# One load for a whole tile of x, from the fifth tile on, in place of two

## The chip, the cores and the metric

The kernel runs on one core of a Trainium2 chip. The metric is the device time of one execution in microseconds (us), the median over several runs. A run that the hardware profiler recorded gives the trace. Its span runs from the first to the last instruction, and the run's own time is a little longer than that. All times in the text without another word are microseconds from the start of the span.

## The reference

An autoencoder's forward pass in float32: `h = sigmoid(x @ w + b)` and `y = sigmoid(h @ w.T)`, with x of 1024 x 10202, w of 10202 x 32, b of 32 values and y of 1024 x 10202. x is nearly all zeros, but it comes in and is multiplied as a dense matrix.

```python
h = jax.nn.sigmoid(x @ w + b)
y_pred = jax.nn.sigmoid(h @ w.T)
```

## The kernel before, in words

The 1,024 rows are cut into 8 tiles of 128 rows, numbered 0 to 7, and the 10,202 columns into 5 chunks of 2,048 (the last one overlaps the fourth). `x_sb` and `y_sb` have two halves each, one for even and one for odd tiles, so tile t + 2 goes where tile t was.

TensorE does four things. It turns a chunk of x (L388): 16 transposes of 128 x 128, in 4 rounds of 4, each round into one bank of PSUM; the semaphore `round_turned` counts the rounds, 20 a tile. VectorE copies each round to `turned` (L313). TensorE then adds it into the hidden sums with the weights (L395). A small product adds up four partial sums (L403, `add_quarters`), and ScalarE makes the hidden layer out of it (L270). Last, TensorE decodes a chunk (L414), and ScalarE takes two sigmoids of it into `y_sb` (L257).

The order on TensorE is written out in `chunk_step` and the loop that calls it. In tile t's step for chunk c it turns chunk c of tile t, adds chunk c - 1, and then decodes chunk c - 1 of tile t - 1. At chunk 0 it turns chunk 0 of tile t, adds the last chunk of tile t - 1 and decodes the last chunk of tile t - 2. At chunk 1 `add_quarters(t - 1)` stands ahead of the turning.

Loads of x are issued on SP's queue, one behind the other. Tiles 0 and 1 come in pieces of their own. From tile 2 on (`tile_step` in the block of SP) a tile comes in two parts, given by `MOVES = [0, 3]`: chunks 0 to 2, 24,576 bytes a row, 3.15 MB; and chunks 3 and 4, 16,232 bytes a row, 2.08 MB. The first part of tile t + 2 is issued when chunks 0 to 2 of tile t are turned, the second when all 20 rounds are. TensorE waits for the first part at chunk 0 and for the second at chunk 3 (`turn`, the semaphores `x_loaded`).

Stores of y go out on ScalarE's queue in the same two parts (`store`, L234): the first part of tile t after its fourth chunk's first sigmoid, the second after the next tile's first. Tile 3 is an exception: half of its second part goes out on GpSimd's queue, in rows of 8,040 bytes, and the other half on ScalarE's, in rows of 8,192 bytes. Ahead of its sigmoids of tile t ScalarE waits until the same part of tile t - 2 has been stored (`stored`).

Of the kernel before, what the change touches and what calls it, by code (L numbers as in the profile page):

```python
# [5 lines left out]
def rec_autoencoder(nc: bass.Bass, x: bass.AP, w: bass.AP, b: bass.AP, y: bass.AP):  # L6
# [15 lines left out]
    ROWS, V = x.shape  # L22
# [3 lines left out]
    TILES = ROWS // P  # L26
    BLOCKS = -(-V // P)
    ROUND = 4
    ROUNDS = BLOCKS // ROUND
    CHUNK_ROUNDS = 4  # L30
# [9 lines left out]
    MOVES = [0, 3]  # L40
# [15 lines left out]
    x_tiles = x.rearrange("(t p) v -> t p v", p=P)  # L56
    y_tiles = y.rearrange("(t p) v -> t p v", p=P)

    def chunk_cols(c):

        start = min(c * CHUNK, V - CHUNK)
        return slice(start, start + CHUNK)

    def move_cols(k):

        return slice(MOVES[k] * CHUNK, V if k + 1 == len(MOVES) else MOVES[k + 1] * CHUNK)

    def move_stop(k):

        return CHUNKS if k + 1 == len(MOVES) else MOVES[k + 1]  # L70

    ctx = ExitStack()
    with ctx:
        def sb(name, shape, dt=f32):
            return ctx.enter_context(nc.sbuf_tensor(name, shape, dt))
# [4 lines left out]
        def sem(name):  # L80
            return ctx.enter_context(nc.semaphore(name))

        x_sb = sb("x_sb", [P, 2, CHUNKS * CHUNK])
# [33 lines left out]
        x_loaded = [sem(f"x_loaded{i}") for i in range(2 * len(MOVES))]  # L117
        round_turned = sem("round_turned")
# [20 lines left out]
        def early(t):  # L139

            return isinstance(t, int) and t == 0
# [7 lines left out]
        @block.sync  # L149
        def _(sp):  # L150
            def load(t, parity, k):
                cols = move_cols(k)
                sp.dma_start(x_sb[:, parity, cols], x_tiles[t, :, cols]).then_inc(x_loaded[parity * len(MOVES) + k], 16)

            def load_first(c):
                cols = slice(c * CHUNK, min(V, (c + 1) * CHUNK))
                sp.dma_start(x_sb[:, 0, cols], x_tiles[0, :, cols]).then_inc(x_first[c], 16)  # L157

            def tile_step(t, parity):
                for k in range(len(MOVES)):  # L160
                    sp.wait_ge(round_turned, ROUNDS * t + move_stop(k) * CHUNK_ROUNDS)
                    load(t + 2, parity, k)

            load_first(0)
            load_first(1)
            sp.dma_start(w_part[:, 0:W_FIRST, :], w_rows[:, 0:W_FIRST, :]).then_inc(w_loaded, 16)  # L166
            load_first(2)
            sp.dma_start(w_part[:, W_FIRST:, :], w_rows[:, W_FIRST:, :]).then_inc(w_more_loaded, 16)  # L168
            sp.dma_start(w_sb[:, CHUNKS - 1, :, :].rearrange("p m d -> p (m d)"), w_end_rows  # L169
                         ).then_inc(w_end_loaded, 16)  # L170
            load_first(3)
            load_first(4)
            for k, chunks in enumerate(SECOND):
                cols = slice(chunks.start * CHUNK, min(V, chunks.stop * CHUNK))
                sp.dma_start(x_sb[:, 1, cols], x_tiles[1, :, cols]).then_inc(x_second[k], 16)
            with sp.Fori(0, (TILES - 2) // 2) as i:
                for e in range(2):
                    tile_step(2 * i + e, e)
            for each in stored:
                sp.wait_ge(each, 16 * TILES // 2)  # L180
            sp.wait_ge(wide_stored, 16)
            sp.wait_ge(rest_stored, 16)
            sp.wait_ge(moved_ahead, 16)
            sp.wait_ge(moved_between, 16)
# [174 lines left out]
        def _(pe):  # L359
            def wait_copied(t, r):  # L360
                if early(t) and r % 2:
                    pe.wait_ge(round_copied_act, r // 2 + 1)
                else:
                    pe.wait_ge(round_copied, copies_done(t, r))

            def turn(t, parity, use, c, started):

                if early(t):
                    pe.wait_ge(x_first[c], 16)
                elif isinstance(t, int) and t == 1:  # L370
                    for k, chunks in enumerate(SECOND):
                        if c == chunks.start:
                            pe.wait_ge(x_second[k], 16)
                elif c in MOVES:
                    pe.wait_ge(x_loaded[parity * len(MOVES) + MOVES.index(c)], 16 * use)
                blocks = x_sb[:, parity, chunk_cols(c)].rearrange("r (p m) -> r m p", p=P)
                for r in range(c * CHUNK_ROUNDS, (c + 1) * CHUNK_ROUNDS):
                    bank = turn_ps[r % TURN_BANKS]

                    if r >= TURN_BANKS:  # L380
                        wait_copied(t, r - TURN_BANKS)
                    elif started and r < 2:
                        wait_copied(t - 1, ROUNDS + r - 2)
                    elif started:
                        wait_copied(t - 1, ROUNDS - TURN_BANKS)
                    for j in range(ROUND):
                        m = r % CHUNK_ROUNDS * ROUND + j
                        ins = nc.tensor.transpose(bank[:, j * P:(j + 1) * P], blocks[:, m, :], ident[:, :])  # L388
                    ins.then_inc(round_turned, 1)
# [28 lines left out]
            def chunk_step(t, parity, use, c, decodes_late):  # L418
                if c == 1:
                    add_quarters(t - 1)  # L420
                turn(t, parity, use, c, True)
                if c == 0:
                    add(t - 1, 1 - parity, CHUNKS - 1)
                    if decodes_late:
                        decode(t - 2, parity, CHUNKS - 1, False)
                elif c == 1:

                    pe.wait_ge(h_ready, t)
                    add(t, parity, 0)
                else:  # L430
                    add(t, parity, c - 1)
# [5 lines left out]
            for c in range(CHUNKS):  # L437
                turn(0, 0, None, c, False)
                if c == 1:
                    pe.wait_ge(w_loaded, 16)  # L440
                if c == W_FIRST + 1:
                    pe.wait_ge(w_more_loaded, 16)
                if c >= 1:
                    add(0, 0, c - 1)
# [8 lines left out]
            with pe.Fori(0, (TILES - 2) // 2) as i:  # L453
                for e in range(2):
                    t = 2 * i + 2 + e
# [36 lines left out]
```

## Time and profile before

| | |
|---|---|
| median of 3 runs | 208.31 us (208.30 to 209.09) |
| profiled execution, its own time | 207.06 us |
| its span | 205.3 us |
| granted TensorE clock over the span | 0.96 |
| TensorE matmul busy | 176.5 us, 86% |
| VectorE, ScalarE busy | 101.5 and 86.6 us |
| moved by DMA | 85.06 MB, 414 GB/s over the span |
| largest waits of TensorE's matmuls | 4.0 us for x, 2.4 us for sigmoids |

Busy time of an engine is a sum over its instructions, and a busy engine need not be the one that the end waits for. The two queues that matter here are q1, SP's (loads), and q10, ScalarE's (stores); q0 is GpSimd's.

### The profile page before, as it was taken

To read this page: it belongs to the slowest core of one execution; us is meant where nothing else is said; L and a number is where in the kernel's file an instruction comes from. 1 tells how busy PE (TensorE), PEld (TensorE's weight loads), DVE (VectorE), ACT (ScalarE), POOL (GpSimd) and SP (SyncE) were. 2 spreads that over 40 slices of the span, in tenths; PEclk is the share of its full clock that TensorE was granted. 3 is DMA by queue.
4 is the path that set the end of the run, shared out by engine and by line. 5 is a ranking of instruction groups with operands and counts; after the bars stand their busy time and mean duration, and the time that the engine had idled before them with its cause. 6 is when DMAs were issued, how large, how long until landed. Compare 5 with 4: busy or idle time off the path is not lost.

```text
span 205.3 us, 5431 instructions
## 1 busy us (share of the span) xinstructions
PE 176.5 (86%) x2272; PEld 128.2 (62%) x2272; DVE 101.5 (49%) x166; ACT 86.6 (42%) x100; POOL 4.7 (2%) x16
## 2 busy tenths in 40 slices
PE   6887899999999999999999999999989999664000
PEld 6776786677776777767777677776667776310000
DVE  0475775456654566654666546665446665000000
ACT  2332203454533464335543445443453643599000
POOL 5000000000000000000001100000000000000000
PEclk9999999999999999999999999999999999999555
DMA  6999999999999999999999999999999999999993
GB/s 222 420 415 418 443 436 436 400 457 377 420 426 430 433 445 414 425 422 447 420 426 436 427 438 426 422 418 450 437 438 410 427 445 405 443 424 425 432 409 130
DMA packets 6148, 85.06 MB, mean 414 GB/s; under 512 B 760, under 2 KB 760, under 8 KB 1656
## 3 DMA queue, kind: packets, MB, share of 16 engines
q1 hardware_dynamic: 3568, 43.10, 50.0%
q10 hardware_dynamic: 2312, 40.76, 46.5%
q0 software_dynamic: 256, 1.03, 1.2%
q8 instruction: 9, 0.15, 0.3%
q14 instruction: 3, 0.02, 0.0%
HBM read 43.10 MB, written 41.79 MB: 414 GB/s over the span
## 4 chain that ended last, share of the span: by engine, by line
PE 59%; DMA 23%; ACT 5%; SPq 2%; issue 1%; DVE 1%; DVEq 0%; ACTq 0%
PE work_ps L388 30%; DMA x_sb<-in_r_x_dram 23%; PE logit_ps L414 14%; PE work_ps L395 13%; ACT y_sb L257 5%; PE work_ps L403 1%; SPq L157 1%; DVE w_cols L324 0%; DVE turned L313 0%; SPq L169 0%; SPq L168 0%; SPq L166 0%; ACT h_sb L270 0%; DVE w_sb L347 0%; DVE quarters L319 0%
## 5 line engine op out<-in xcount | busy, mean ns | idle before, releaser
L313 DVE COPY turned<-work_ps 128x512 f32<-128x512 f32 x150 | 93.9, 684 | 72.0 <-PE work_ps L388 71.9
L257 ACT ACTIVATE y_sb<-logit_ps 128x1024 f32<-128x1024 f32 x74 | 71.8, 1025 | 63.6 <-PE logit_ps L414 63.6
L388 PEld LDWEIGHTS work_ps<-ident,x_sb 128*128 128x128 f32 x640 | 78.1, 195 | 30.8 <-issue 21.3
L388 PE MATMUL work_ps<-ident,x_sb 128*128 128x128 f32 x640 | 88.9, 288 | 4.8 <-DMA x_sb<-in_r_x_dram 4.0
L414 PE MATMUL logit_ps<-w_cols,h_sb 32*128 32x512 f32 x296 | 42.2, 640 | 2.4 <-ACT y_sb L257 2.4
L395 PE MATMUL work_ps<-turned,w_sb 128*32 128x128 f32 x1280 | 43.2, 276 | 0.0
L395 PEld LDWEIGHTS work_ps<-turned,w_sb 128*32 128x32 f32 x1280 | 32.5, 109 | 5.5 <-issue 0.8
L414 PEld LDWEIGHTS logit_ps<-w_cols,h_sb 32*128 32x128 f32 x296 | 11.6, 182 | 11.1 <-issue 6.7
L270 ACT ACTIVATE h_sb<-work_ps,bias 128x128 f32<-128x128 f32 x8 | 2.9, 368 | 24.2 <-PE work_ps L403 24.2
L242 ACT COPY turned<-work_ps 128x512 f32<-128x512 f32 x10 | 5.9, 587 | 12.9 <-PE work_ps L388 12.9
L403 PEld LDWEIGHTS work_ps<-quarters,same_d 128*128 128x128 f32 x16 | 2.4, 188 | 6.0 <-DVE quarters L319 5.2
L257 ACT ACTIVATE y_sb<-work_ps 128x1024 f32<-128x1024 f32 x6 | 6.0, 1089 | 0.0
L414 PE MATMUL work_ps<-w_cols,h_sb 32*128 32x512 f32 x24 | 3.4, 638 | 1.9 <-ACT y_sb L257 1.4
L324 DVE STREAM_TRANSPOSE w_cols<-w_sb 128x512 f32<-128x512 f32 x5 | 4.9, 1035 | 0.0
L436 PE MATMUL work_ps<-ident 128*128 128x128 f32 x16 | 3.5, 408 | 1.5 <-POOL ident L205 1.5
L403 PE MATMUL work_ps<-quarters,same_d 128*128 128x128 f32 x16 | 3.9, 326 | 0.4 <-DVE quarters L319 0.4
L436 PEld LDWEIGHTS work_ps<-ident 128*128 128x128 f32 x16 | 3.2, 224 | 1.5 <-POOL ident L205 1.5
L201 POOL DMA_DIRECT2D out_dram<-y_sb x2 | 1.3, 672 | 107.4 <-ACT y_sb L257 107.4
L319 DVE COPY quarters<-work_ps 128x128 f32<-128x128 f32 x8 | 2.3, 292 | 2.8 <-PE work_ps L395 2.1
L414 PEld LDWEIGHTS work_ps<-w_cols,h_sb 32*128 32x128 f32 x24 | 1.0, 182 | 3.7 <-ACT y_sb L257 3.0
L286 ACT ACT_TABLE_LOAD x1 | 1.3, 1283 | 2.7 <-issue 2.7
L197 POOL DMA_DIRECT2D spare<-in_r_x_dram x2 | 1.3, 626 | 0.3 <-issue 0.3
(13 smaller groups left out, 3.4 us busy)
## 6 DMA issues: line engine op xcount, KB each, us to landing
out_dram<-y_sb ACTq DMA_DIRECT2D x8, 3072.0 KB, 21.4
x_sb<-in_r_x_dram SPq DMA_DIRECT2D x6, 3072.0 KB, 25.9
x_sb<-in_r_x_dram SPq DMA_DIRECT2D x7, 2029.0 KB, 26.3
out_dram<-y_sb ACTq DMA_DIRECT2D x7, 2029.0 KB, 20.6
x_sb<-in_r_x_dram SPq DMA_DIRECT2D x5, 1024.0 KB, 10.0
x_sb<-in_r_x_dram SPq DMA_DIRECT2D x1, 2048.0 KB, 21.7
w_sb<-in_L_rec_w_dram SPq DMA_DIRECT2D x2, 512.0 KB, 9.1
out_dram<-y_sb ACTq DMA_DIRECT2D x1, 1024.0 KB, 29.1
```

The costliest lines, as they stand in the source:

```text
L157: sp.dma_start(x_sb[:, 0, cols], x_tiles[0, :, cols]).then_inc(x_first[c], 16)
L242: nc.scalar.copy(turned[:, r % TURNED, :], turn_ps[r % TURN_BANKS][:, :]).then_inc(round_copied_act, 1)
L257: nc.scalar.activation(cols[:, e * per:(e + 1) * per, :], logits[:, e * per * BANK:(e + 1) * per * BANK].rearrange("p (g v) -> p g v", v=B ...
L270: nc.scalar.activation(h_sb[:, parity, :], sum_ps[:, P:2 * P], ACT.Sigmoid, bias=bias[:, 0:1]).then_inc(h_ready, 1)
L313: nc.vector.tensor_copy(turned[:, slot, :], bank[:, :]).then_inc(round_copied, 1)
L319: nc.vector.tensor_copy(quarters[:, :], sum_ps[:, 0:P]).then_inc(quarters_copied, 1)
L324: nc.vector.transpose(w_cols[:, c, :].rearrange("k (i m) -> k m i", i=D), w_sb[:, c, :, :]).then_inc(w_cols_ready, 1)
L388: ins = nc.tensor.transpose(bank[:, j * P:(j + 1) * P], blocks[:, m, :], ident[:, :])
L395: ins = nc.tensor.matmul(sum_ps[j * D:(j + 1) * D, 0:P], w_sb[:, c, r % CHUNK_ROUNDS * ROUND + j, :], turned[:, (parity * ROUNDS + r) % TU ...
L403: nc.tensor.matmul(sum_ps[:, P:2 * P], same_d[:, :], quarters[:, :], start=True, stop=True).then_inc(sum_ready, 1)
L414: ins = nc.tensor.matmul(logits[:, g * BANK:(g + 1) * BANK], h_sb[at, parity, :], w_cols[at, c, :], start=True, stop=True)
L436: nc.tensor.transpose(turn_ps[0][:, 0:P], ident[:, :], ident[:, :])
```

## The change

For tiles 2 and 3 the two parts stay as they were. From tile 4 on, SP issues one load of the whole tile, when all 20 rounds of tile t are turned. It raises the semaphore that the first part raised, so TensorE waits for all of it at chunk 0. At chunk 3 TensorE waits for a count of 16, which the load of tile 2 or 3 has already given. The loop of SP is written out, since its steps are no longer alike.

```diff
             def tile_step(t, parity):
-                for k in range(len(MOVES)):
-                    sp.wait_ge(round_turned, ROUNDS * t + move_stop(k) * CHUNK_ROUNDS)
-                    load(t + 2, parity, k)
+                sp.wait_ge(round_turned, ROUNDS * (t + 1))
+                sp.dma_start(x_sb[:, parity, 0:V], x_tiles[t + 2, :, :]).then_inc(x_loaded[parity * len(MOVES)], 16)
...
-            with sp.Fori(0, (TILES - 2) // 2) as i:
-                for e in range(2):
-                    tile_step(2 * i + e, e)
+            for t in range(2):
+                for k in range(len(MOVES)):
+                    sp.wait_ge(round_turned, ROUNDS * t + move_stop(k) * CHUNK_ROUNDS)
+                    load(t + 2, t, k)
+            for t in range(2, TILES - 2):
+                tile_step(t, t % 2)
...
                 elif c in MOVES:
-                    pe.wait_ge(x_loaded[parity * len(MOVES) + MOVES.index(c)], 16 * use)
+
+                    pe.wait_ge(x_loaded[parity * len(MOVES) + MOVES.index(c)], 16 if MOVES.index(c) else 16 * use)
```

On SP, after the loads of tiles 0 and 1, the kernel before has a loop that runs three times; one pass loads an even and an odd tile (6144 columns are the first part, 4058 the second):

```order
L153 ISA [waits round_turned]
L153 DMA x_sb<-in_r_x_dram 128x6144
L161 REGISTER_ALU
L153 ISA [waits round_turned]
L153 DMA x_sb<-in_r_x_dram 128x4058
L161 ISA
L153 ISA [waits round_turned]
L153 DMA x_sb<-in_r_x_dram 128x6144
L161 REGISTER_ALU
L153 ISA [waits round_turned]
L153 DMA x_sb<-in_r_x_dram 128x4058
```

The changed kernel has at the same place on SP:

```order
L153 DMA x_sb<-in_r_x_dram 128x6144 [waits round_turned]
L153 DMA x_sb<-in_r_x_dram 128x4058 [waits round_turned]
L153 DMA x_sb<-in_r_x_dram 128x6144 [waits round_turned]
L153 DMA x_sb<-in_r_x_dram 128x4058 [waits round_turned]
L161 DMA x_sb<-in_r_x_dram 128x10202 [waits round_turned] x4
```

The eight part loads of the loop's second and third pass (tiles 4 to 7) have become four single loads of 10,202 columns. On TensorE the instructions and their order stay; in the loop of the changed kernel the two places with a wait for x in an even tile's step read, at chunk 0 (the loop's start) and further down at chunk 3:

```order
L366 ISA [waits x_loaded0]
L391 MATMUL work_ps<-ident,x_sb 128x128 [waits round_copied]
...
L417 MATMUL logit_ps<-w_cols,h_sb 128x512 [waits probs_ready]
L417 MATMUL logit_ps<-w_cols,h_sb 128x512 x3
L391 MATMUL work_ps<-ident,x_sb 128x128 [waits round_copied,x_loaded1]
L391 MATMUL work_ps<-ident,x_sb 128x128 x3
```

Both waits stand where they stood (there they are L364 and L388); what moved is the data they stand for, which from tile 4 on all belongs to the first one.

## Rows read from the trace of the kernel before

**Rows 1.** The page: engines over the span, and DMA in 40 slices.

```profile
PE 176.5 (86%) x2272; PEld 128.2 (62%) x2272; DVE 101.5 (49%) x166; ACT 86.6 (42%) x100; POOL 4.7 (2%) x16
...
DMA  6999999999999999999999999999999999999993
```

**Rows 2.** Second parts of the loads of tiles 4 to 7: issue, landing.

```profile
L153 SPq DMA_DIRECT2D x_sb<-in_r_x_dram x1: 333/333/333, 64.6 to 64.6; - x1
...
DMA to landing us min/median/max: 26.3/26.3/26.3
...
x_sb<-in_r_x_dram SPq DMA_DIRECT2D x1, 2029.0 KB, 28.9
...
x_sb<-in_r_x_dram SPq DMA_DIRECT2D x1, 2029.0 KB, 33.5
...
L153 SPq DMA_DIRECT2D x_sb<-in_r_x_dram x1: 333/333/333, 129.2 to 129.2; - x1
...
DMA to landing us min/median/max: 34.9/34.9/34.9
```

**Rows 3.** The chain in order of time: start, us, what (tiles 4, 5 and 7 begin).

```profile
88.06 2.23 PE work_ps L388 x16
...
109.59 2.23 PE work_ps L388 x16
...
120.76 32.52 DMA x_sb<-in_r_x_dram
...
153.40 2.30 PE work_ps L388 x16
```

**Rows 4.** DMA queues from 66.7 to 74.5, then from 141.2 to 147.7: packets, MB.

```profile
DMA packets 175, 3.42 MB, mean 438 GB/s; under 512 B 16, under 2 KB 16, under 8 KB 16
...
q1 hardware_dynamic: 86, 2.11, 62.9%
q10 hardware_dynamic: 89, 1.30, 39.1%
...
DMA packets 166, 2.80 MB, mean 431 GB/s; under 512 B 16, under 2 KB 16, under 8 KB 16
...
q1 hardware_dynamic: 84, 2.06, 73.7%
q10 hardware_dynamic: 82, 0.74, 26.7%
```

**Rows 5.** Stores: tile 3 first, tile 5 second, tile 6 first, tile 7 second part.

```profile
L234 ACTq DMA_DIRECT2D out_dram<-y_sb x1: 338/338/338, 109.7 to 109.7; - x1
...
DMA to landing us min/median/max: 28.8/28.8/28.8
...
L234 ACTq DMA_DIRECT2D out_dram<-y_sb x1: 338/338/338, 162.5 to 162.5; - x1
...
DMA to landing us min/median/max: 17.5/17.5/17.5
...
L234 ACTq DMA_DIRECT2D out_dram<-y_sb x1: 338/338/338, 175.1 to 175.1; - x1
...
DMA to landing us min/median/max: 12.4/12.4/12.4
...
L234 ACTq DMA_DIRECT2D out_dram<-y_sb x1: 339/339/339, 190.1 to 190.1; - x1
...
DMA to landing us min/median/max: 14.6/14.6/14.6
```

**Rows 6.** Timeline in tile 7's step for chunk 1: first decode and first sigmoid.

```profile
161.16 1.14 PE L414 MATMUL logit_ps<-w_cols,h_sb 32*128 32x512 f32 x8
...
162.43 1.02 ACT L257 ACTIVATE y_sb<-logit_ps 128x1024 f32<-128x1024 f32 x1 [2.00 <-PE logit_ps L414]
```

**Rows 7.** DMA issues from 0 to 1.2: the kernel's first load, us to landing.

```profile
x_sb<-in_r_x_dram SPq DMA_DIRECT2D x1, 1024.0 KB, 5.0
```

## The prediction

> **What bounds the kernel now.** I read the page first. The DMA row stands at 9 in every slice but the first and the last, and TensorE is busy for 86% of the span [rows 1]. So both are nearly full, and the question is which of them the end hangs on. Tile 7 (the eighth; the diff's fifth is tile 4) answers it. The chain shows that it did not begin one period of 21.5 us after tile 6, at 152.6, but at 153.4, when the first part of its load came in [rows 3]. Tiles 4 and 5 still began exactly 21.5 us apart [rows 3]. A tile moves 5.22 MB in and 5.22 MB out (1,024 rows of 40,808 bytes, in eight tiles). In 21.5 us that would take 486 GB/s. The queue windows give 438 and 431 GB/s [rows 4], and the last three stores, 7.30 MB, took from 187.5 to 204.7 [rows 5], which is 425. I use 428 below. The transfers therefore fall behind by some 1.2 MB a tile from tile 2 on. The time from issue to landing of the second part of a load shows it: 26.3, 28.9, 33.5, 34.9 us [rows 2]. TensorE has been living on a lead, and by tile 7 the lead is gone. After 190.1 nothing but a full store queue is left.
>
> So there are two limits. One is the DMA total, which nothing in this change alters. The other is that the queue must never run dry: a gap in it is added to the end one to one. I look for such a gap.
>
> **What the change does, part by part.**
>
> Removed: the first part of the load of tiles 4 to 7, which went out when three fifths of tile t were turned, 8.4 us before the second part. Now all 5.22 MB go out when the second part did: at 64.6, 86.2, 107.7 and 129.2 if nothing slips, the last being 19.6 us after tile 5 began at 109.59 [rows 2, 3]. Four issues fewer on SP cost and give nothing, since SP only waits there. The unrolled loop of SP costs nothing for the same reason; there is nothing behind a load on SP but the next load. At chunk 3 TensorE's wait is now satisfied at once; it gained nothing there before either.
>
> Added: TensorE waits at chunk 0 for the whole tile instead of three fifths. What is queued behind that wait is the turning of the chunk, the last sums of the tile before, its hidden layer, and so every later sigmoid and store.
>
> The price hangs on when a whole tile lands, and no row shows a load of 40,808-byte rows. I bound it from both sides by how loads and stores share the engines. From 66.7 to 74.5 loads had 24,576-byte rows and stores 16,232-byte rows. The packets were 86 against 89, and the bytes 2.11 against 1.30 MB [rows 4]. From 141.2 to 147.7, with store rows of 8,192 bytes, it was 84 against 82 packets and 2.06 against 0.74 MB [rows 4]. So the two queues take turns by row, not by byte: a longer row gets a larger share. The Trainium skill says the same of the queues ("DMA: Bandwidth & Descriptors", Queues, rings and completion order: an engine goes round the queues packet by packet), and the trace agrees with it in those two windows.
>
> *Bound one: a row stays one packet.* 128 load rows pass beside 128 store rows of 20,404 bytes on average: 7.84 MB at 428 GB/s, 18.3 us a tile, and the load has two thirds (285 GB/s), the stores one third (143). Tile 4 issued at 64.6 lands at about 83 to 85, ahead of 88.06 [rows 3]. Tiles 5, 6 and 7 land at 104.5, 126.0 and 147.5, ahead of 109.6, 131.1 and 152.6. No load is late. But the deficit of 1.2 MB a tile now falls on the stores alone. Before, the first part of tile 3's store landed at 109.7 + 28.8 = 138.5 [rows 5], when some 0.6 MB of tile 6 (half of 428 GB/s until 141.2) and all of tile 7 were unread, 5.8 MB. Now at 138.5 tile 7 has had 9.3 us at 285 GB/s, and 2.6 MB are unread. So 3.2 MB more have been read and 3.2 MB fewer written, which is that whole store (3.15 MB). It then gets 143 GB/s for 9.0 us until 147.5 (1.3 MB) and the rest at 428: it lands at 151.9. ScalarE waits for it, because tile 5 writes the same half of y_sb. That wait stands where tile 6's first sigmoid stands in tile 7, 9.0 us after the start [rows 6, 3]: at 140.1. ScalarE is 11.8 us late. TensorE's next decode waits for that sigmoid; it stands a chunk step (a fifth of 21.5) after the decode at 7.8 us [rows 6], at 143.2, and the two halves of the sigmoid used to be done at 142.0. So 1.2 us are absorbed, TensorE stands for 10.6, and tile 7 begins at 163.2 instead of 153.4: 9.8 late.
>
> *Bound two: bytes are shared equally* (a long row travels as two packets, say). Then the load queue moves just as in the run before, for it was never empty: the last byte of tiles 4, 5, 6, 7 landed at 90.9, 115.1, 141.2 and 164.1 [rows 2], and those become the starts. The new issue times (86.2, 110.6, 134.8) all lie ahead of the landing of the load before, so the queue still has no gap. Tile 7 begins at 164.2: 10.8 late.
>
> The two bounds meet within 1 us, by two different waits. That is what makes me fairly sure of the size.
>
> *What the tail absorbs.* In the run before, tile 5's second store landed at 180.0 and tile 6's first store, issued at 175.1, right behind it at 187.5 [rows 5]. Now all reads and all stores up to 180.0 have been done by 180.0 as before (full queue), but tile 6's first store goes out at 175.1 + 9.8 = 184.9. The queue is dry from 180.0. Into an empty queue a transfer takes extra: the kernel's first load of 1.05 MB took 5.0 us [rows 7], of which 2.45 are moving, so 2.5 us. It lands at 184.9 + 2.5 + 7.35 = 194.8. The other three follow without a gap, since the last is issued at 199.9 and reached only at about 207: 17.2 us more, 212.0. Against 204.7 that is +7.3 us. With bound two it is +8.3.
>
> **The sum.** I take bound one, because the windows show turns by row, and the row of 24,576 bytes is already one packet. Profiled execution: 207.06 + 7.3 = 214.4 us (span 205.3 to 212.6). The median of the runs before, 208.31, lies 1.25 above the profiled one; with the same addition it becomes 215.6 us.
>
> **Rivals.**
>
> 1. *Bound two*: TensorE waits for x at chunk 0 of tiles 4 to 7, ScalarE never for a store. 216.6 us. For it: a long row may be cut. Against it: no packet of the trace is a cut row.
>
> 2. *The lateness is split and disappears in the tail; no change.* The tail hides 180.0 - 2.5 - 175.1 = 2.4 us of lateness. If loads get some 55% of the engines, each tile starts only a us or two late, that lets the stores catch up, and tile 3's store lands with a small delay as well. Tile 7 would begin near 156. Price 0 to +1.5 us: 208.3 us. It decides from the point at which both waits stay under 2.4 us, which needs a share clearly above one half and clearly under two thirds; neither row length here suggests it. The full DMA row speaks for it, since the same bytes pass the same full engines.
>
> 3. *Faster: long rows and fewer transfers raise the rate.* If everything after 66.7 went at the best window's 438 instead of 428 GB/s [rows 4], 138 us would shrink by 3.2 and the result be 205.1 us, provided that neither wait appears. It needs long rows to be cheaper and the stores to keep their pace, and the latter contradicts the windows. The Trainium skill has a fixed cost of about 2 us for a DMA on GpSimd's path ("DMA: Bandwidth & Descriptors", Anatomy of one DMA); four loads fewer would then be worth 8 us, an estimate from that page that gives 200.3 us. The trace does not bear it out here: the engines work straight through every landing, so the fixed part lies beside other transfers.
>
> 4. *Bound one in part*: a slightly better rate brings tile 3's store in some us sooner, and the loss is 2.5 to 5 us. 212 us.
>
> **How the numbers follow.** Bound one 45%, bound two 30%, bound one in part 7%, no change 14%, faster 4%. The prediction is 215.6. The range takes in both bounds (215.6 and 216.6, with 1.5 us above for the start-up of a dry queue and a slower tile 3 store) and the partial case below: 211.0 to 218.0, leaving out about 18%. A measurement of this kernel tells about 0.5% (1 us) from no change. Slower by more than that: the first three and a part of the fourth, 0.86. Within it 0.10, faster 0.04.
>
> **What the profile after would show.** Loads of tiles 4 to 7 issued 21.5 us apart near 64.6, 86.2, 107.7 and 129.2. Bound one: they land in about 18 to 20 us, load windows hold two thirds of the bytes, TensorE never waits for x after tile 3, and one wait of ScalarE on a store, of some 12 us at about 140, holds TensorE's decode. Bound two: load waits of about 3 us at tiles 4 to 6 and no ScalarE wait. In both: tile 7 begins near 163 to 164, a dip of the DMA row near 180 to 186, and the last store lands near 212. I am wrong if the DMA row has no dip, if tile 7 begins before 156, or if the mean rate between 66 and 180 rises above 435 GB/s.

## The result, and the profile after

The change makes the kernel 5% slower: 218.3 us (median of 6 runs, 216.9 to 219.1) against 207.97 (6 runs, 206.8 to 209.1), a ratio of 1.0505 with a 95% interval of 1.0465 to 1.0545. The forecast was 215.6 us, with a range to 218.0: right in direction and in the kind of wait, but 2.7 us too small, and even the upper end of its range lies 0.3 us below the measurement. The profiled execution took 219.13 us, its span 217.3.

The page of the changed kernel, rows that answer to [rows 1], with the granted clock and the rate in the same 40 slices:

```profile
PE 179.7 (83%) x2272; PEld 130.6 (60%) x2272; DVE 101.3 (47%) x166; ACT 86.5 (40%) x100; POOL 4.7 (2%) x16
...
PE   6976899999999999999999999970099999966200
...
PEclk9996999999999999999999999998579999999855
DMA  6999999999999999999998999999997876099995
GB/s 232 422 411 429 428 447 410 436 431 416 416 423 393 370 400 433 460 399 452 406 470 369 442 454 373 406 412 431 416 428 338 381 311 284 3 425 387 434 431 245
```

There are two holes. TensorE does nothing in two slices from 147 to 157, and the clock sinks there. DMA does nothing in one slice from 185 to 190, where it was at 9 before; in the four slices ahead of that one its rate is already down to between 284 and 381 GB/s. The waits from 60 us on (engine and line waited for; us in total, times, longest) name what opened the first hole:

```profile
ACT y_sb L259 <- DMA out_dram<-y_sb: 18.6, 2, 14.7
...
PE logit_ps L417 <- ACT y_sb L259: 14.1, 4, 11.7
...
PE work_ps L391 <- DMA x_sb<-in_r_x_dram: 0.2, 1, 0.2
```

TensorE, which was made to wait for all of x, waits for it 0.2 us. ScalarE stands for 14.7 us until a store has landed, and TensorE 11.7 for ScalarE. The chain in order of time (start, us, what) shows which store: the one issued at 111.8, tile 3's first part.

```profile
111.81 43.47 DMA out_dram<-y_sb
...
155.30 0.34 ACT y_sb L259
...
157.29 2.09 PE logit_ps L417 x8
159.38 2.55 PE work_ps L391 x16
161.93 1.01 PE work_ps L398 x32
...
164.01 2.15 PE work_ps L391 x16
...
168.24 2.23 PE work_ps L391 x16
...
171.48 1.07 PE logit_ps L417 x8
```

It took 43.5 us to land, against 28.8 before [rows 5]. Tile 7 begins at 168.24 instead of 153.40 [rows 3]. The decode and the turning right after the wait take 2.09 and 2.55 us; the same work takes 1.07 and 2.15 at full clock (at 171.48 and 164.01 in the same chain). The granted clock is 0.50 from 152 to 160 us, the lower of its two levels (1.2 of 2.4 GHz). TensorE had been idle since 145.6, and the clock fell while it stood.

The load of tile 5 (issue, landing), and the queues from 91 to 104 us and from 74 to 86, which answer to [rows 2, 4]:

```profile
L161 SPq DMA_DIRECT2D x_sb<-in_r_x_dram x1: 328/328/328, 88.1 to 88.1; - x1
...
DMA to landing us min/median/max: 23.1/23.1/23.1
```

```profile
DMA packets 204, 5.63 MB, mean 433 GB/s; under 512 B 16, under 2 KB 16, under 8 KB 16
...
q1 hardware_dynamic: 97, 3.96, 71.0%
q10 hardware_dynamic: 105, 1.65, 29.8%
...
q1 hardware_dynamic: 79, 3.22, 64.8%
q10 hardware_dynamic: 76, 1.87, 36.3%
```

From 91 to 104 the stores had rows of 16,232 bytes, and of 24,576 in some 25 of them. Of q10's 105 packets 16 are the small ones at a transfer's end, so 97 load rows passed beside 89 store rows: nearly turns by row, with 40,808 bytes as one packet, and 71% of the bytes for the loads. From 74 to 86 every store row had 24,576 bytes and there are no small packets: 79 load rows beside 76 store rows, and 63% of the bytes for the loads. The last stores (tile 5 second part, tile 6 first, tile 7 second: issue, landing), as in [rows 5]:

```profile
L236 ACTq DMA_DIRECT2D out_dram<-y_sb x1: 338/338/338, 177.2 to 177.2; - x1
...
DMA to landing us min/median/max: 6.4/6.4/6.4
...
L236 ACTq DMA_DIRECT2D out_dram<-y_sb x1: 338/338/338, 189.9 to 189.9; - x1
...
DMA to landing us min/median/max: 9.8/9.8/9.8
...
L236 ACTq DMA_DIRECT2D out_dram<-y_sb x1: 338/338/338, 204.9 to 204.9; - x1
...
DMA to landing us min/median/max: 11.9/11.9/11.9
```

The queue was empty once tile 5's store had landed at 183.6, the next store went out at 189.9, and the last landed at 216.8.

### The profile page after: what moved, and what is told of

Read it like the earlier page. It is cut to its first block, busy times and chain, and to the rows that moved or that the text cites. A ratio compares the mean times of both kernels' runs of the same rounds, so it can differ in the third digit from the quotient of the medians.

```text
span 217.3 us, 5382 instructions
## 1 busy us (share of the span) xinstructions
PE 179.7 (83%) x2272; PEld 130.6 (60%) x2272; DVE 101.3 (47%) x166; ACT 86.5 (40%) x100; POOL 4.7 (2%) x16
## 4 chain that ended last, share of the span: by engine, by line
PE 57%; DMA 26%; ACT 6%; DVE 2%; issue 2%; SPq 1%; ACTq 0%; DVEq 0%
PE work_ps L391 28%; DMA out_dram<-y_sb 20%; PE logit_ps L417 14%; PE work_ps L398 13%; DMA x_sb<-in_r_x_dram 6%; ACT y_sb L259 6%; PE work_ps L406 1%; SPq L157 1%; DVE w_cols L326 1%; DVE turned L315 1%; SPq L168 0%; SPq L167 0%; SPq L165 0%; ACT h_sb L272 0%; DVE w_sb L349 0%
## 5 line engine op out<-in xcount | busy, mean ns | idle before, releaser
L391 PEld LDWEIGHTS work_ps<-ident,x_sb 128*128 128x128 f32 x640 | 80.2, 196 | 31.3 <-issue 21.7
L391 PE MATMUL work_ps<-ident,x_sb 128*128 128x128 f32 x640 | 90.8, 292 | 4.7 <-DMA x_sb<-in_r_x_dram 4.0
L417 PE MATMUL logit_ps<-w_cols,h_sb 32*128 32x512 f32 x296 | 43.1, 653 | 14.2 <-ACT y_sb L259 14.1
## 6 DMA issues: line engine op xcount, KB each, us to landing
x_sb<-in_r_x_dram SPq DMA_DIRECT2D x4, 5101.0 KB, 23.4
```

What stands on the lines that cost most here:

```text
L417: ins = nc.tensor.matmul(logits[:, g * BANK:(g + 1) * BANK], h_sb[at, parity, :], w_cols[at, c, :], start=True, stop=True)
```

## The experiments

The theory (A) has four parts: the two queues take turns by row; the long load rows pass the stores; tile 3's store is late, so that ScalarE and then TensorE stand; and the tail hides part of it. The change has three ingredients: the late issue, the wait for all of it, and the long row. The first three kernels take them apart.

**Late issue alone.** Edit to the changed kernel (and the wait at chunk 3 as before):

```diff
                 sp.wait_ge(round_turned, ROUNDS * (t + 1))
-                sp.dma_start(x_sb[:, parity, 0:V], x_tiles[t + 2, :, :]).then_inc(x_loaded[parity * len(MOVES)], 16)
+                for k in range(len(MOVES)):
+                    load(t + 2, parity, k)
```

> Loads of tiles 4 to 7 in two parts with the short rows of before (24,576 and 16,232 bytes), but both issued late, when all of tile t is turned; TensorE waits for each part where it did before. Theory A (the two queues take turns by row, and only the long rows took the stores' share): the load queue is never empty in the kernel before, so a later issue changes nothing in when the parts land (about 80, 91, 104, 115, 131, 141, 153, 164 us); ratio 0.995 to 1.01. Rival B (the late issue is what costs, since the queue has gaps): tile 7 begins some 10 us late, ratio 1.03 to 1.05.

Measured: 1.0056 (1.0015 to 1.0096). This is within what A had. But A also had the parts landing as before, and that is not so: tile 6's first part landed at 134.4 instead of 130.9, TensorE waited 3.3 us for it, and tile 7 began at 158.5, 5.1 us late. Yet the span grew by only 1.9 us: the tail hides the rest.

**The wait alone.** Edit to the kernel before:

```diff
-                elif c in MOVES:
-                    pe.wait_ge(x_loaded[parity * len(MOVES) + MOVES.index(c)], 16 * use)
+                elif c == 0:
+                    pe.wait_ge(x_loaded[parity * len(MOVES)], 16 * use)
+                    pe.wait_ge(x_loaded[parity * len(MOVES) + 1], 16 * use)
```

> Loads just as before in two parts with early first parts, but TensorE waits for both parts at chunk 0 (from tile 2 on; for tiles 2 and 3 both parts were in by then within 0.3 us). Theory A: the wait alone, with short rows, gives the second of the two forecast cases: load waits of 2 to 3 us at each of tiles 4 to 7, tile 7 begins near 164 us, no wait of ScalarE on a store, ratio 1.04. Rival C (the wait costs only where the stores' wait appears too): ratio under 1.015.

Measured: 1.0407 (1.0317 to 1.0497). The timeline shows TensorE's three waits for x (in brackets), at tiles 4, 5 and 6:

```profile
90.66 2.30 PE L389 MATMUL work_ps<-ident,x_sb 128*128 128x128 f32 x16 [2.32 <-DMA x_sb<-in_r_x_dram]
...
114.82 2.30 PE L389 MATMUL work_ps<-ident,x_sb 128*128 128x128 f32 x16 [2.57 <-DMA x_sb<-in_r_x_dram]
...
142.87 3.67 PE L389 MATMUL work_ps<-ident,x_sb 128*128 128x128 f32 x16 [6.46 <-DMA x_sb<-in_r_x_dram]
```

No store was waited for. The starts 90.7, 114.8 and 142.9 are those of the prediction's second bound (90.9, 115.1, 141.2) within 2 us. After the wait of 6.5 us the turning takes 3.67 us instead of 2.15, with a granted clock of 0.50 from 142 to 148 us: the clock again, which no bound had in it. Tile 7 then begins at 166.5 without a wait of its own.

**Late issue and wait, short rows**: both edits together.

> Both edits of the change with short rows: two parts, both issued late, both waited for at chunk 0. It differs from the changed kernel in the row length of the transfer alone. Theory A: as the wait alone, ratio 1.04, and the stall is TensorE's on x, tile after tile, with no wait of ScalarE on a store. Rival D (long rows play no part in which wait appears): one wait of ScalarE of 12 to 15 us on a store as in the changed kernel, ratio 1.05.

Measured: 1.0548 (1.0471 to 1.0626), the same as the changed kernel within the intervals; A's 1.04 lies below the interval. But the stall is another one, TensorE's on x in three waits, and none on a store:

```profile
PE work_ps L392 <- DMA x_sb<-in_r_x_dram: 11.0, 3, 6.0
```

So D falls, though its ratio fits: the row length decides which wait appears, and the price is nearly the same either way, as the two bounds said.

**A middle share, first try.** Rows 0 to 63 whole, rows 64 to 127 in two pieces:

```diff
-                sp.dma_start(x_sb[:, parity, 0:V], x_tiles[t + 2, :, :]).then_inc(x_loaded[parity * len(MOVES)], 16)
+                sp.dma_start(x_sb[0:64, parity, 0:V], x_tiles[t + 2, 0:64, :]).then_inc(x_loaded[parity * 2], 16)
+                for cols, each in ((slice(0, V // 2), x_loaded[parity * 2 + 1]), (slice(V // 2, V), x_third[parity])):
+                    sp.dma_start(x_sb[64:P, parity, cols], x_tiles[t + 2, 64:P, cols]).then_inc(each, 16)
```

> The changed kernel with rows 0 to 63 of a tile loaded whole (40,808 bytes) and rows 64 to 127 in two pieces of 20,404, so that 1.5 pieces a row take turns with the stores' rows; TensorE waits for all three transfers at chunk 0. Tiles 2 and 3 have their second part in two loads of a chunk each. Theory A: the loads' share lies between one half and two thirds, the lateness is split between loads and stores, and nearly all of it vanishes in the tail: ratio 1.00 to 1.02, tile 7 begins between 156 and 160 us. Rival E (any whole-tile wait costs the same, whatever the share): 1.04 to 1.05.

Measured: 1.153 (1.142 to 1.164), outside both. The page shows why it tells nothing of the share: DMA is busy throughout, and the rate is far down from 66 us on, where the loads by half a tile's rows begin.

```profile
DMA  7999999999996999998999999999899999549996
GB/s 254 411 419 430 426 449 399 457 396 420 430 286 173 313 357 324 345 293 264 343 406 340 301 325 353 396 391 243 239 317 370 423 432 395 234 194 410 455 410 263
```

**The middle share, second try**: the same with even rows whole and odd rows in two pieces (`0:P:2` and `1:P:2` in place of `0:64` and `64:P`).

> Rows of even number whole (40,808 bytes), rows of odd number in two pieces, TensorE waits for all at chunk 0. The kernel that did this with rows 0 to 63 and 64 to 127 took 1.15 of before, with the DMA engines busy and only some 170 to 400 GB/s moved; here every transfer covers all partitions' range. Theory A: the rate stays near 428 GB/s, the loads' share lies between one half and two thirds, lateness is split and mostly vanishes in the tail: ratio 1.00 to 1.02. Rival F (a transfer of 64 rows is slow wherever its rows lie): ratio above 1.08.

Measured: 1.0451 (1.0386 to 1.0517). The rate is back, at 413 to 428 GB/s in four windows from 66 to 153 us, so F falls; but so does A's number. TensorE waits for x four times, 9.3 us in all. One of these waits, 2.7 us, is at tile 3, whose load is not a mixed one: this kernel waits for the whole of it too. The mixed transfers, the whole rows first and the pieces behind them, were in 25 to 29 us after the issue of the last piece. A tile issued when tile t is turned is needed 23.4 us later. I had counted only the moving, 21.4 us by turns (9.14 MB of load and store rows at 428 GB/s), and left out what a load takes at both ends. In the changed kernel that is directly seen: tile 5's load was issued at 88.1, its first row began at 91.9 and its last one ended at 109.9, 18 us of rows as forecast, and it landed at 111.2. So 18.3 became 23.1, and it was in time by 0.4 us. By this sum the no-change rival had no room at a smaller share; one such share was run.

**Tile 7 alone in one load** (SP issues tiles 2 to 6 in two parts; TensorE's waits to match).

> One part of the change: tile 7 alone comes in one load of whole rows, issued late and waited for at chunk 0; tiles 2 to 6 as before. TensorE's loop has its last pass written out. Theory A: the long rows start only when tile 6's second part has landed (141 us), land near 158 to 160, tile 7 begins 5 to 6 us late, of which the full store queue hides at least 2.4; no store is waited for, since the waited one landed at 138.5. Ratio 1.00 to 1.02. Rival G (each whole-tile load has a fixed price of a quarter of the whole): 1.012; rival H (the last tile's wait is all of it): 1.05.

Measured: 1.0125 (1.0078 to 1.0173). The load, issued at 129.8, landed at 157.8 and tile 7 began there, after a wait of 4.4 us for x and none on a store. A's times hold, though the ratio alone would suit G too.

**Tiles 4 and 5 alone in one load**, tiles 6 and 7 in two parts.

> The other part: tiles 4 and 5 whole, tiles 6 and 7 in two parts, issued and waited for as before. TensorE's loop has its last pass written out. Theory A: no load is late anywhere (tiles 4 and 5 land near 85 and 105 us), and yet the price is paid later by the stores: tile 3's first store is passed by some 2.5 MB more of loads and lands near 148 to 150 us instead of 138.5, ScalarE waits for it 8 to 10 us, ratio 1.02 to 1.04. Rival H (the cost is the wait for a whole tile at tiles 6 and 7): ratio 0.995 to 1.01.

Measured: 1.0179 (1.0114 to 1.0245), just under A's 1.02 to 1.04 and with 1.02 in its interval. TensorE never waits for x after 60 us; ScalarE's waits there are

```profile
ACT y_sb L260 <- DMA out_dram<-y_sb: 13.0, 3, 7.7
```

and the chain names the same store, landed at 148.2:

```profile
112.17 36.04 DMA out_dram<-y_sb
```

ScalarE's longest wait, 7.7 us, was for that store. This is the clearest single proof of the mechanism. The last long load landed at 111.7, and its price fell due 36.5 us later, in another queue, at tiles that load just as before. H falls: its ratio of 0.995 to 1.01 lies below the interval, and it had no such wait.

**The changed kernel again**, for the spread of its start.

> The changed kernel once more, unchanged, beside the next one. Its first profile began tile 2 at 47.1 us where the kernel before began it at 45.0. If that offset belongs to a run and not to the change, other executions spread by about 2 us, and with a tile 2 near 45 us tile 7 begins near 166 us instead of 168.2. Ratio 1.045 to 1.055 again.

Measured: 1.0489 (1.0431 to 1.0548). This time tile 2 began at 45.9, tile 3's store landed at 153.9 and tile 7 began at 167.2. Over all the profiles tile 2 began at 44.9 to 45.9 in some and at 47.0 to 47.4 in others. Most of them have the same code ahead of it, so most of the 2 us of the first profile's start belong to the execution.

**The clock.** I filled the wait in tile 6 with transposes, ahead of the decode that waits:

```diff
+                        if isinstance(t, int) and t == 6 and c == 2:
+                            wait_copied(t, 3 * CHUNK_ROUNDS - 3)
+                            for _ in range(34):
+                                nc.tensor.transpose(turn_ps[0][:, 0:P], ident[:, :], ident[:, :])
```

> The changed kernel with 34 extra transposes on TensorE (9.4 us at 0.277 us each) in tile 6, ahead of the decode that waits for tile 3's store for 11.7 us; their results are overwritten, and nothing of the computation is left out. TensorE's loop has its last pass written out. In the changed kernel the granted clock fell in that wait and the decode and the turning after it took 2.09 and 2.55 us instead of 1.07 and 2.15. Theory I (1.4 us of the loss are the fallen clock): the clock stays at full there, the decode takes about 1.1 us, and the ratio is 0.3 to 0.7% below the unfilled kernel's. Rival J (TensorE is not what sets the time after the wait): same ratio within 0.2%; if the fill overruns the wait, it is slower.

Measured: 1.0585 (1.0523 to 1.0648), no better than the 1.0489 of the unfilled kernel beside it, and if anything slower. The fill was too short: back to back the transposes took 3.9 us and not 9.4, and 6.7 us of idle time were left behind them. The clock fell in those, and after the wait the decode took 2.09 us and the turning 3.68. So it does not test I. With 84 of them, and the changed kernel beside it on the same chip:

> As the kernel with the filled wait, with 84 extra transposes in place of 34. There they took 0.116 us each, 3.93 us in all, TensorE stood for another 6.7 us, the clock still fell, and the turning after the wait took 3.68 us. 84 of them take 9.7 us of a wait of 10.5 to 11.7. Theory I: the clock stays full after the wait, decode and turning take 1.1 and 2.2 us, tile 7 begins 1.4 us earlier than unfilled, and the ratio is 0.3 to 0.7% below that of the changed kernel beside it. Rival J: the ratio does not differ, or rises because the fill overruns the wait.

> The changed kernel, unchanged, on the same chip as the filled one, for the comparison. 1.045 to 1.055.

Measured: filled 1.0362 (1.0294 to 1.0431), unfilled 1.0501 (1.0427 to 1.0575); medians 216.1 and 219.3 us. The timeline of the filled kernel (L464 is the fill):

```profile
146.70 9.39 PE L464 MATMUL work_ps<-ident 128*128 128x128 f32 x84
154.96 1.03 ACT L259 ACTIVATE y_sb<-logit_ps 128x1024 f32<-128x1024 f32 x1 [13.22 <-DMA out_dram<-y_sb]
...
156.95 1.14 PE L417 MATMUL logit_ps<-w_cols,h_sb 32*128 32x512 f32 x8 [0.86 <-ACT y_sb L259]
158.02 2.22 PE L391 MATMUL work_ps<-ident,x_sb 128*128 128x128 f32 x16
...
166.48 2.30 PE L391 MATMUL work_ps<-ident,x_sb 128*128 128x128 f32 x16
```

and of the unfilled one:

```profile
155.80 1.02 ACT L259 ACTIVATE y_sb<-logit_ps 128x1024 f32<-128x1024 f32 x1 [14.84 <-DMA out_dram<-y_sb]
...
157.79 2.09 PE L417 MATMUL logit_ps<-w_cols,h_sb 32*128 32x512 f32 x8 [11.80 <-ACT y_sb L259]
159.81 3.15 PE L391 MATMUL work_ps<-ident,x_sb 128*128 128x128 f32 x16
...
169.20 2.30 PE L391 MATMUL work_ps<-ident,x_sb 128*128 128x128 f32 x16
```

It is the same wait of ScalarE, for the same store. The stretch from 158 to 160 us, filled and then unfilled, has the granted clock as the third number from the end:

```profile
158.00:160.00 2.00, 2.00 (x20) 1.91 (x16) 1.23 (x3) 1.84 (x2) 0.00 (x0) 1.00 1.00 430
...
158.00:160.00 2.00, 2.00 (x9) 0.50 (x10) 0.00 (x0) 0.06 (x1) 0.00 (x0) 0.50 0.94 406
```

The clock is 1.00 with the fill and 0.50 without it. From the landing to tile 7's start it is 11.5 us filled (154.96 to 166.48) and 13.4 unfilled (155.80 to 169.20). The fallen clock costs 1.9 us in these two profiles; the store also landed 0.8 us sooner in the filled one, for a reason that I do not know, and the rest of the 3.2 us between the medians is within the intervals. Theory I holds, with a larger price than I gave it: 1.4% between the two ratios, where I had 0.3 to 0.7%.

## Why the prediction was wrong in size, point by point

In short: the step that failed is the price put on TensorE's stand at tile 6. The prediction let the decode and the turning behind the wait run at full clock; they ran at the lower one, which costs 1.4 to 2.0 us in the profiles, and with the wait filled the median is 216.1 us instead of 219.3. Second, it kept the DMA engines at 428 GB/s all the way to tile 3's store, and they moved less. The points:

- **What bounds the kernel.** Held. The late issue alone moves tile 7 by 5.1 us and the span by 1.9; a gap in the queue, 183.6 to 189.9 after, is what the end shows.
- **Turns by row; a row of 40,808 bytes is one packet.** Held nearly: 79 load rows beside 76 store rows and 97 beside 89, and 18 us of rows for tile 5. The Trainium skill's rule that an engine goes round its queues packet by packet ("DMA: Bandwidth & Descriptors", Queues, rings and completion order) therefore carried over, within these counts, to a row longer than any that the trace had shown. I had misread the two windows of [rows 4]. In each, 16 of q10's packets are small ones, and some store rows had 24,576 bytes, so it was 86 load rows beside 73 and 84 beside 66: the loads had somewhat more than every other turn.
- **When the loads land.** Mis-sized: forecast 18.3 us after issue plus at most the rest of the load before; measured 22.3, 23.1, 23.6 and 25.9. I gave a start-up of 2.5 us to the store in the tail and none to the loads, though now each goes into an empty load queue. That it did little harm is luck, since 23.4 us were to be had: TensorE waited 0.2 us for x in the first profile and 0.7 and 0.5 in the other two of the changed kernel. It is also why my middle-share kernel missed.
- **The wait.** Held in kind: tile 3's first store, ScalarE, then TensorE's decode; no wait for x to speak of. Not forecast was ScalarE's other wait, 3.8 us until 134.8 for tile 2's second part, which TensorE hardly felt. Forecast of the landing of tile 3's store 151.9; measured 155.3 in the first profile and 153.9 in the second, whose tile 2 began 2.05 and 0.9 us later than before. The forecast took the queues as full at 428 GB/s. From 66.5 to 152.6 us 35.8 MB moved instead of 37.1, some 3 us of transfer, and the worst stretch is the one from 66 to 74, before and then after:

```profile
DMA packets 182, 3.48 MB, mean 435 GB/s; under 512 B 18, under 2 KB 18, under 8 KB 18
...
DMA packets 109, 2.80 MB, mean 350 GB/s; under 512 B 16, under 2 KB 16, under 8 KB 16
```

In the changed kernel tile 3's load had landed at 64.7 and tile 4's was issued only at 66.6. The store queue was nearly empty too: tile 0's last store landed at 69.1, and tile 1's first was issued at 68.7. The kernel with 34 transposes, which differs from the changed one only from tile 6 on, began tile 2 at 45.0. There tile 4's load was issued at 64.5, before tile 3's had landed at 66.9, the stretch had 445 GB/s, and tile 3's store landed at 152.6, within 0.7 us of the forecast.

- **Tile 7's start: the step that failed.** Forecast 9.8 us late. Measured 14.8, of which 2.05 were there at tile 2, so 12.7. The sum ended the wait at full speed. In fact the decode (2.09 for 1.07) and the turning (2.55 for 2.15) ran at the lower clock: 1.4 us in this profile, 1.9 in the filled and unfilled pair. TensorE's stand itself was 11.7 us against 10.6, 1.1 more. Of the remaining 0.4, 0.2 is the wait for x. With the clock held up, the kernel measures 1.036; the forecast was 1.035. That they agree so closely is partly luck, since in that profile the store landed 3 us later than forecast.
- **The tail.** Held in length: from tile 7's start to the last landing forecast 48.8 us, measured 48.6 (51.3 before). The gap itself lay elsewhere: I had the queue full until 180.0 and dry from there to 184.9. Measured, it was thin from 167 to 169 (146 GB/s) and from 176 to 178 (37 GB/s), and dry from 183.6 to 189.9. It did not matter to the sum, because tile 6's first store goes out 21.7 us after tile 7's start in both kernels.
- **Rivals.** Bound two is what happens with short rows (1.041, 1.055). The no-change rival named a share of some 55%; the one mixture that was run did not get there (1.045). Faster, and bound one in part by a better rate: the long rows raised no rate (416 GB/s from 66.5 to 152.6 us, 431 before).

Still open: whether a tile 2 that begins late costs the changed kernel more than the kernel before. In the changed kernel and the two filled ones tile 3's store landed at 152.6, 153.9, 155.3, 155.0 and 155.8 with tile 2 at 45.0, 45.9, 47.0, 47.2 and 47.3, so there the lateness is passed on to the wait in full. But the kernel before has only one profile, at 44.9. I did not test it.

## What to carry to other kernels

When two queues share engines that are always full, a load is not free because it lands in time. Ask whose turn its bytes took, and follow that queue to the next buffer it must free, here 36 us and a tile or two further on. Row length sets the share. The late issue was nearly free where the other queue still had work, and cost rate (350 GB/s from 66 to 74 us) where it had none. And a stall of TensorE as long as these (4 to 12 us) is to be costed as the stall and the slower work behind it.

## What the runs showed of the hardware that I had not expected

- With loads of 64 neighbouring rows (0 to 63, then 64 to 127) under way, loads and stores together moved at 272 to 354 GB/s in four windows from 66 to 153 us, with the DMA engines busy, against 413 to 428 with the same bytes in alternate rows: 1.153 against 1.045 of the time before.
- The clock's price. In the changed kernel the granted clock was 0.50 from 152 to 160 us, the last 3 us of them with work, and the decode and turning there took 1.4 to 2.0 us longer than at full clock. In the kernel with 84 transposes in the wait it was 1.00 from 140 to 200.
- 34 transposes of one block, back to back at full clock, went at one in 0.116 us, where the 16 that turn a chunk of x take 2.15 us, one in 0.134.
